# Windowed attention, router gate and shared experts of a language-model tower as one instruction list, with softmax sums divided out before the transposes

**Trace summary.** How to read it: one execution, slowest core, us unless ns; L and a number is a source line. 1 busy time by engine, 2 the same in 40 slices (tenths; PEclk the granted TensorE clock), 3 DMA queues, 4 the chain that set the end, 5 groups by cost and what they waited for, 6 DMA issues and landing times. The chain is left out here.

```text
span 2284.4 us, 42946 instructions
## 1 busy us (share of the span) xinstructions
PE 2099.9 (92%) x16462; PEld 1693.9 (74%) x16462; DVE 1291.7 (57%) x3264; ACT 1015.4 (44%) x3484; POOL 148.8 (7%) x183
## 2 busy tenths in 40 slices
PE   4899999999999999999999779898999899799990
PEld 3688888888888888888888557677777888577770
DVE  4676767676767677676766355555545653122222
ACT  3556566666565666656565224343434211111110
POOL 4000000000000000000000000000000103200005
PEclk8999999999999999999999989999999799799995
DMA  6000000100003000000000030000000100034436
GB/s 168 1 1 2 1 2 2 64 2 1 2 1 137 2 1 2 1 1 2 1 2 1 15 149 1 1 0 0 0 1 1 59 1 11 22 127 156 156 108 122
DMA packets 28541, 75.79 MB, mean 33 GB/s; under 512 B 5821, under 2 KB 18845, under 8 KB 24914
## 3 DMA queue, kind: packets, MB, share of 16 engines
q1 hardware_dynamic: 16722, 58.64, 7.4%
q0 software_dynamic: 3840, 7.44, 2.1%
q10 hardware_dynamic: 7808, 7.34, 0.9%
HBM read 59.68 MB, written 16.78 MB: 33 GB/s over the span
## 5 line engine op out<-in xcount | busy, mean ns | idle before, releaser
L415 ACT ACTIVATE probs<-bank,nmax 128x256 f32<-128x256 f32 x1024 | 475.2, 479 | 415.1 <-DVE nmax L562 415.1
L562 DVE TENSOR_REDUCE nmax<-bank 128x2 f32<-128x512 f32 x512 | 317.8, 683 | 213.1 <-PE bank L294 213.1
L307 PE MATMUL bank<-ident,probs 128*128 128x128 f32 x2048 | 271.9, 276 | 4.0 <-DVE pts L570 4.0
L307 PEld LDWEIGHTS bank<-ident,probs 128*128 128x128 f32 x2048 | 232.4, 141 | 38.5 <-DVE pts L570 21.6
L339 PE MATMUL bank<-yT,weights 128*128 128x256 f32 x1024 | 248.4, 386 | 2.0 <-ACT yT L402 1.1
L351 PE MATMUL bank<-weights,aT 128*128 128x256 f32 x1024 | 232.7, 380 | 2.5 <-DVE aT L618 1.2
L415 ACT ACTIVATION_READ_ACCUMULATOR probs<-bank,nmax 128x1 f32 x1024 | 215.8, 211 | 0.0
L339 PEld LDWEIGHTS bank<-yT,weights 128*128 128x128 f32 x1024 | 184.4, 190 | 39.0 <-ACT aT L438 11.6
L351 PEld LDWEIGHTS bank<-weights,aT 128*128 128x128 f32 x1024 | 189.4, 190 | 26.8 <-DVE aT L618 1.6
L570 DVE COPY pts<-bank 128x512 f32<-128x512 f32 x256 | 172.9, 675 | 38.3 <-PE bank L307 38.2
L1004 ACT ACTIVATE w_probs<-w_bank,w_nmax 128x144 f32<-128x144 f32 x256 | 113.4, 524 | 155.4 <-DVE w_nmax L1160 155.4
(11 more groups left out here) (196 smaller groups left out, 2818.4 us busy)
## 6 DMA issues: line engine op xcount, KB each, us to landing
we<-in_experts SPq DMA_DIRECT2D x16, 1024.0 KB, 5.0
weights<-in_wtok SPq DMA_DIRECT2D x4, 2048.0 KB, 18.4
we<-in_experts SPq DMA_DIRECT2D x16, 512.0 KB, 5.5
expert_rows<-weights SPq DMA_DIRECT2D x10, 512.0 KB
weights<-in_wtok SPq DMA_DIRECT2D x4, 1024.0 KB
xrows<-expert_rows SPq DMA_DIRECT2D x16, 256.0 KB, 5.6
expert_outs<-ye ACTq DMA_DIRECT2D x16, 256.0 KB, 5.8
wqkv<-in_wqkv SPq DMA_DIRECT2D x1, 3072.0 KB, 18.4
```

The lines of the kernel that those rows point to most:

```text
L307: last = pe.transpose(g[:, (NT * x + kb) * P:(NT * x + kb + 1) * P], p[:, x, kb * P:(kb + 1) * P], ident[:])
L415: last = nc.scalar.activation(probs[u % 8][:, x, :], g[:, x * S:(x + 1) * S], ACT.Exp, bias=nmax[j % 2][:, col:col + 1], accum_out=rsum[j ...
L562: nc.vector.tensor_reduce(nmax[j % 2][:, col:col + 2], g[:].rearrange("p (x s) -> p x s", x=2), AX.X, ALU.max, negate=True).then_inc(s_max, 1)
```

**Starting point.**

| what | value |
|---|---|
| median of three runs | 2289.73 us (2285.56 to 2290.01) |
| the profiled execution: its own time, its span | 2286.21 us, 2284.4 us |
| TensorE matmul, busy | 2099.9 us (92%) |
| VectorE, busy | 1291.7 us (57%) |
| ScalarE, busy | 1015.4 us (44%) |
| GpSimd, busy | 148.8 us (7%) |
| mean granted TensorE clock | 0.966 of full speed |
| last encoder matmul ends, first windowed scores start | 1307.7 us, 1347.87 us |
| shared experts on TensorE | 1798.00 to 1998.6 us |
| first transpose of the routed experts | 1999.91 us |

**Task.**

```python
h = emb[x] + _pos_encoding(s, D)              # B, S, D = 8, 256, 256
for l in range(4):                            # encoder: 16 heads of 16, feed-forward 1024
    ...
h = _layer_norm(h, norm_a, norm_b)
# second attention, of _layernorm(h): 16 heads of 64, windows of 128, 16 memory keys in front
h2 = rmsnorm(_layernorm(h), gamma)
q, k, v = jnp.split(h2 @ w_qkv, 3, axis=-1)   # 256 -> 3 x 1024
k = jnp.concatenate([pmk, k], axis=3)         # 144 keys to a window
v = jnp.concatenate([pmv, v], axis=3)
sim = jnp.where(mask, jnp.einsum('bwhid,bwhjd->bwhij', q, k) * scale, -jnp.inf)
attn = jax.nn.softmax(sim, axis=-1)
h = h + jnp.einsum('bwhij,bwhjd->bwhid', attn, v)... @ w_out
# mixture, of _layernorm(h)
logits = flat @ gate_w                        # 2048 tokens, 16 experts, top 2
... each expert keeps its `capacity` = 320 best tokens
shared = mean of 2 swiglu experts (256 -> 512 -> 256) of all tokens
h = h + routed experts + shared
```

**Patch.**

- The attention and the gate with the shared experts become one block, `attention_and_shared`, with one unrolled list of 34 steps in place of the four loop turns. A step `(s, c)` does scores of group G = 4s + c and turns and multiplies group G - 1.
- VectorE multiplies the exponentials (144 x 8 columns) by the reciprocals of their sums before they are turned (`norm_probs`). `r_T`, its copy, the spreading copy and `o_norm` go; ScalarE copies the outputs.
- Units of projection stand at marked places of each step, and normalisation, transposes, logits and choice of the gate for earlier sequences are spread over the steps. Of the shared experts' units, 15 stand in the steps of sequence 7 and after; the other slots follow with the search, which starts at slot 21 of 96. A down unit now takes four slots of half the length.
- The norms of sequences 0 and 1 and the q and k projections of sequence 0 stand in the last jobs of the encoder.
- `pts`, `oT`, `v`, `yn` and `yT` have one buffer instead of two; weights of the first routed experts load where `wqkv` was.

```diff
--- before.py
+++ after.py
+        SECOND = {(JOBS, 0): [("w", "yT", 0), ("w", "q", 0)], (JOBS, 1): [("w", "q", 1), ("w", "q", 2)], (JOBS, 2): [("w", "q", 3)],
+                  (JOBS + 1, 0): [("w", "k", 0)], (JOBS + 1, 1): [("w", "k", 1), ("w", "k", 2), ("w", "k", 3)]}
...
+            def second(u):
+                _, n, i = u
+                g = acquire(pe, u)
+                if n == "yT":
+                    pe.wait_ge(norm.s_yn, 1)
+                    for k in range(KD):
+                        for i in range(NT):
+                            last = pe.transpose(g[:, k * S + i * P:k * S + i * P + P], norm.yn[:, i, k * P:(k + 1) * P], ident[:])
+                    return filled(last, u)
+                if n == "q" and i == 0:
+                    pe.wait_ge(s_w2, 32)
+                    evacuated(pe, ("w", "yT", 0))
+                for x in range(2):
+                    m = "qk".index(n) * CT + 2 * i + x
+                    for k in range(KD):
+                        last = pe.matmul(g[:, x * S:(x + 1) * S], wqkv[:, k, m * P:(m + 1) * P],
+                                         w_yT[:, k, :], start=(k == 0), stop=(k == KD - 1))
+                filled(last, u)
...
+                    if (j, c) == (JOBS + 1, 0):
+                        for u in SECOND[j, c]:
+                            second(u)
...
-def windowed_attention(nc, io, h, ident, wqkv, wout, s_w2, zeros, XS, YS, s_zero, shared_w, s_shared):
-        pts = [sb(f"w_pts{i}", [P, 9, P]) for i in range(2)]
-        oT = [sb(f"w_oT{a}", [P, CT, S]) for a in range(2)]
-        rT = [sb(f"w_rT{i}", [P, 4, P]) for i in range(2)]
...
-                def r_T(grp):
-                    u = (grp // 4, "rT", grp % 4)
-                    g = acquire(pe, t, u)
-                    T["rb_ready"].wait(pe, grp + 1)
-                    for m in range(4):
-                        last = pe.transpose(g[:, m * P:(m + 1) * P], rb[grp % 2][:, 2 * m:2 * m + 2, :], ident[:])
-                    filled(last, u)
...
-                for grp in range(9):
-                    if grp < 8:
-                        scores(grp)
-                    for j in range(4):
-                        if grp >= 1 and j < 3:
-                            turn_probs(grp - 1, j)
-                        if grp >= 2 and j == 1:
-                            pv(grp - 2)
-                        if grp >= 2 and j == 2:
-                            r_T(grp - 2)
-                pv(7)
-                r_T(7)
-                fill(tail)
-                project_out(1, t)
...
-                def recips(grp):
-                    a, i = grp // 4, grp % 4
-                    evacuated(dve, t, (a, "S", 4 * i + 3))
-                    link(nc.vector.reciprocal(rinv[a][:, 8 * i:8 * i + 8], rsum[a][:, 8 * i:8 * i + 8]))
-                    after()
-                    nc.vector.tensor_copy(rb[grp % 2][:], rinv[a][:, 8 * i:8 * i + 8].rearrange("p (n x) -> p n x", x=1)
-                                          .to_broadcast((P, 8, DH2))).then_inc(sems["rb_ready"], 1)
...
-                def o_norm(grp):
-                    a, w, half = grp // 4, (grp % 4) // 2, grp % 2
-                    evacuated(dve, t, (a, "rT", grp % 4))
-                    g = take(dve, t, (a, "o", grp % 4))
-                    release(nc.vector.tensor_tensor(oT[a][:, 4 * half:4 * half + 4, w * P:(w + 1) * P],
-                                                    g[:].rearrange("p (m s) -> p m s", m=4), rT[grp % 2][:],
-                                                    ALU.mult), (a, "o", grp % 4))
...
+def attention_and_shared(nc, io, h, ident, weights, wqkv, wout, norm, normab, gamma, pmk, w_yT, w_qT0, w_kT0,
+                         loads, XS, YS, wsel, slot_u):
...
+    EARLY = 15
+    LAST_X, LAST_LG = 17, 18
+    KEYS_AT = 21
+    SEARCH_AT = KEYS_AT + 1
+    RANK_AT = SEARCH_AT + STEPS
+        pts = sb("w_pts", [P, 9, P])
+        oT = sb("w_oT", [P, CT, S])
...
+        early = {(7, 1, "A"): 0, (7, 1, "B"): 1, (7, 1, "D"): 2, (7, 2, "A"): 3, (7, 2, "B"): 4, (7, 2, "C"): 5,
+                 (7, 3, "A"): 6, (7, 3, "C"): 7, (8, 0, "A"): 8, (8, 0, "B"): 9, (8, 0, "C"): 10, (8, 0, "D"): 11,
+                 (8, 1, "A"): 12, (8, 1, "B"): 13, (8, 1, "D"): 14}
...
+            for s in range(B + 1):
+                for c in range(4 if seq(s) else 2):
+                    G = 4 * s + c
+                    if G < GR:
+                        scores(G)
+                    ahead(s, c, "A")
+                    if c == 0 and seq(s):
+                        project("v", s, 0)
+                    if c in (1, 3) and seq(s + 1):
+                        project("q", s + 1, 0 if c == 1 else 3)
+                    if c == 2 and seq(s + 1):
+                        project("k", s + 1, 1)
+                    if 1 <= G <= GR:
+                        turn_probs(G - 1, 0)
+                        turn_probs(G - 1, 1)
+                    ahead(s, c, "B")
+                    if c == 0 and seq(s):
+                        project("v", s, 1)
+                    if c == 0 and seq(s - 2):
+                        logits(s - 2)
+                    if c in (1, 2) and seq(s + 1):
+                        project("q", s + 1, c)
+                    if c == 3:
+                        project_out(s, 0)
+                    if 1 <= G <= GR:
+                        turn_probs(G - 1, 2)
+                    if c == 0 and G >= 1:
+                        pv(G - 1)
+                    ahead(s, c, "C")
+                    if c == 0 and seq(s):
+                        project("v", s, 2)
+                    if c == 1 and seq(s - 1):
+                        project_out(s - 1, 1)
+                    if c in (2, 3) and seq(s + 1):
+                        project("k", s + 1, c)
+                    if c > 0 and G <= GR:
+                        pv(G - 1)
+                    ahead(s, c, "D")
+                    if c == 0 and seq(s):
+                        project("v", s, 3)
+                    if c == 0 and seq(s + 1):
+                        y_T(s + 1)
+                    if c == 1 and seq(s + 1):
+                        project("k", s + 1, 0)
+                    if c == 3 and seq(s - 1):
+                        x_T(s - 1)
...
+            sps = bank[7]
+            for q in range(EARLY, PAIRS * SLOTS):
+                t, n = divmod(q, SLOTS)
+                if n < 2 * UP:
+                    up(("up", t) + divmod(n, UP))
+                else:
+                    a, m = divmod(n - 2 * UP, 4)
+                    down(t, a, *divmod(m, 2))
+                if q == LAST_X:
+                    x_T(B - 1)
+                if q == LAST_LG:
+                    logits(B - 1)
+                selection(q)
...
+            for s in range(B + 1):
+                for c in range(4 if seq(s) else 2):
+                    G = 4 * s + c
+                    exps(G, 0)
+                    exps(G, 1)
+                    ahead(s, c, "A")
+                    if c == 0:
+                        v_out(s, 0)
+                    if c == 1:
+                        q_out(s + 1, 0)
+                    if c == 3:
+                        q_out(s + 1, 3)
+                    if c != 1 or s < B:
+                        copy_pt(G - 1, 0)
+                    exps(G, 2)
+                    exps(G, 3)
+                    ahead(s, c, "B")
+                    if c == 0:
+                        v_out(s, 1)
+                        logits_out(s - 2)
+                    if c in (1, 2):
+                        q_out(s + 1, c)
+                    copy_pt(G - 1, 2)
+                    if c == 0:
+                        o_out(G - 1)
+                    ahead(s, c, "C")
+                    if c == 0:
+                        v_out(s, 2)
+                    if c == 1:
+                        gate_exp(s - 2)
+                    if c > 0:
+                        o_out(G - 1)
+                    ahead(s, c, "D")
+                    if c == 0:
+                        v_out(s, 3)
+                        y_out(s + 1)
...
+            def norm_probs(G):
+                if G >= GR:
+                    return
+                a = G % 2
+                evacuated(dve, ("S", G, 3))
+                do(nc.vector.reciprocal(rinv[a][:], rsum[a][:]))
+                nc.vector.tensor_tensor(probs[a][:], probs[a][:], rinv[a][:].rearrange("p (e n) -> p e n", e=1)
+                                        .to_broadcast((P, KEYS2, 8)), ALU.mult).then_inc(s_probs, 1)
...
+            for s in range(B + 1):
+                for c in range(4 if seq(s) else 2):
+                    G = 4 * s + c
+                    for j in range(4):
+                        mask_max(G, j)
+                    if c == 2:
+                        k_out(s + 1, 1)
+                    copy_pt(G - 1)
+                    ahead(s, c, "A")
+                    if c == 0:
+                        if s == 0:
+                            normalise(1, 4)
```

(159 more changed lines are left out.)

1331 lines of the change are left out of this document (599 added, 732 removed).

**Estimate beforehand.** The prediction took TensorE to bound the changed stretch, busy 102.28 us of 113 in a turn. Removed transposes (14), the boundaries (13 and 16) and filled idle time (10) summed to 53 us, so 2237 us, range 2208 to 2268 us.

**Outcome.** Run time went down by 3.6%.

The changed kernel took 2204.66 us (median of eight runs, 2199.85 to 2209.52) against 2287.64 us of the kernel before in the same rounds: a ratio of 0.9635, with a 95% interval of 0.9621 to 0.9648. That is 83 us less.

A forecast was written before the change was run, and what follows sets the result against it.

The forecast's parts named there:

- transposes that go: In attention: removed transposes of the reciprocals, 4.9 us of records a turn, occupy about 3.5 us, so 14 us in four turns.
- the start of the attention: At the encoder's end: the first windowed transpose waited 15.06 us for the norm; 13 us counted as gained.
- the gate: After attention: a 5.20 us wait, then 21 us of transposes and logits, costing about half inside attention; 16 us gained.
- idle time inside the attention that gets filled: In the four turns: of some 43 us of TensorE idle time (4 x 10.7), only 10 us comes back.
- TensorE work that disappears: In attention and at its two boundaries: removed transposes and cheaper boundaries together give 43 us.
- ScalarE's chain: In each step: the product waits for a copy behind eight exponentials, 6 us, some 10 us after the step's scores begin.
- Units of the shared experts in the last steps: In attention's last steps, where exponentials run out: 15 early units, 27 us, fill the steps.
- The feared slowdown: In attention: overloaded VectorE and single-buffered copies stretch each sequence by 8 us, giving about 2301 us; chance of slower 0.05.

**Why the forecast was right in direction and wrong in size.**

The change puts attention, gate and shared experts into one instruction list, divides the softmax sums out before the transposes, gives scores banks of their own, and starts the attention inside the encoder. It took 83 us off 2287.64 us; the forecast was 53 us, down to 2237 us. It was the sum of four terms: transposes that go, 14 us; the start of the attention, 13 us; the gate, 16 us; and idle time inside the attention that gets filled, 10 us. The first three came out within 3 us; the fourth was 36 us.

**The main cause.** TensorE limits this part, and it now loses less: a stretch of two sequences took 112.7 us before, of which it lost about 21 us against full rate, and takes 100.9 us, of which it loses about 11. Two things were needed together: the new order of units, and PSUM banks (the eight parts of the memory that TensorE writes its results to) given out to suit it. With the new order kept and the banks shared as before (scores and projections in turn over four banks), the kernel took 2304.34 us, 100 us more than the changed one, although the gains at the start of the attention and at the gate were still in it. With the old order kept and both the division and nearly the banks of the change, it took 2283.86 us, 6 us less than the kernel before beside it. Neither half gives the time; both together give it.

**The transposes of the reciprocals, forecast 14 us.** They occupied 16.1 us of TensorE and are gone. The term was right as work, wrong as a gain of its own: the division alone made the kernel before 6 us slower (2296.78 us), since other waits grew by about as much as the transposes had taken (15.6 us) and the matmuls behind them slowed down. Only with new banks was it worth anything (12 us in the old order). The forecast says nothing of banks, so that this term held is in part luck. In the new order the division was not taken out by a run. "TensorE work that disappears" is time only if nothing else sets the pace of the step.

**The start of the attention, forecast 13 us.** The first windowed transpose waited 15.06 us for the norm, and the forecast left a few us of that for the new block. Measured 14 to 16 us: with the first norms and projections put back into the attention block the kernel took 2220.45 us. Right.

**The gate, forecast 16 us.** Before, 21 us of transposes and logits ran at a granted clock of 0.50 behind a wait of 5.20 us. Spread between other work, they occupy 11.1 us in place of 20.0, and the 6.2 us of waits at this place are gone. That is 15 us, read from the two traces and not tested by a run. Right.

**Filling the idle time inside attention, forecast 10 us: this step failed.** What remains of the 83 us is about 36 us (83 - 16 - 16 - 15). From start to start in the two traces it is made up of about 12 us less of visible waits inside the attention, 12 us less for the scores, 8 us less for the transposes of the probabilities and 6 us less for the q and k projections, with the output projections 2 us slower. So the waits that the profile shows gave about what was forecast, and the other 24 us sat in work that it shows as busy. The forecast went wrong here in two ways: it took ScalarE's chain for too long, and it counted too little idle time.

**ScalarE's chain.** The product of probabilities and values was to wait for a copy behind "eight exponentials of 0.525 + 0.224 us, 6 us", some 10 us after the step's scores begin, so that little of the idle time would come back. On ScalarE, after:

```profile
1492.71 0.52 ACT L1296 ACTIVATE w_probs<-w_bank,w_nmax 128x144 f32<-128x144 f32 x1 [3.24 <-DVE w_nmax L1444]
1493.02 0.21 ACT L1296 ACTIVATION_READ_ACCUMULATOR w_probs<-w_bank,w_nmax 128x1 f32 x1
1493.08 0.52 ACT L1296 ACTIVATE w_probs<-w_bank,w_nmax 128x144 f32<-128x144 f32 x1
...
1496.20 0.24 ACT L1296 ACTIVATION_READ_ACCUMULATOR w_probs<-w_bank,w_nmax 128x1 f32 x1
1496.51 0.60 ACT L1320 ACTIVATE weights<-w_bank 128x512 f32<-128x512 f32 x1
1497.00 0.27 ACT L1306 ACTIVATE w_pts<-w_bank 128x128 f32<-128x128 f32 x1
```

From one exponential's start to the next it is 0.37 us, not 0.75: durations of neighbours overlap. Eight of them, with a copy of about half a microsecond between, are done 3.7 us after the first began, and the last copy of the probabilities ends 6.6 us after the scores start at 1490.68. The product begins at 1498.24, straight behind its neighbours. In this step TensorE never waits, and it takes 9.46 us. Over all 32 groups the feared wait does occur, 11 times, but it comes to 9.2 us in all. The profile before already held the check: ScalarE was busy 45.28 us in a turn with eight groups, and eight times 6 us would have been 48 us for exponentials alone.

The Trainium skill, page "Perfetto Trace Analysis", section "Optimizing Scalar/DVE Operations", gives engine-busy times for the fixed overhead of a ScalarE instruction and says that "profiled instruction latency is about twice this", since the second half overlaps with the next instruction. Read as a rule for the whole instruction, which goes further than the page, an estimate for exponential and sum together is half of 0.749 us, some 0.37 us; this trace has 0.37 us.

**The idle time itself was undercounted.** The forecast read it off as "102.28 us of 113" busy, 10.7 us of idle time in a turn of two sequences. At the rates that the same matmuls reach elsewhere in the traces (1.73 us for eight projections, 1.18 us for sixteen scores, 0.11 us for a transpose) the turn held 91.7 us of work, so by this estimate 21 us were lost: half of that sat inside "busy", as stretched scores, slower transposes and matmuls at half clock. After, by the same estimate, two sequences lose 10.7 us of 100.9. The Trainium skill warns on the page "Perfetto Trace Analysis", section "Identifying the Most-Contended Engine", that matmul busy share is no good measure of how close a kernel is to its limit. Its reason is that pipelined instructions look smaller in the trace; here the share read too high, 91% where by the estimate 81% was work.

**Units of the shared experts in the last steps** were to bring most of the 10 us. Without them the kernel took 2207.18 us, about 2 us more. That step was wrong too: they moved, and filled little.

**The feared slowdown, VectorE overloaded in the third step of a sequence,** exists but is small. On VectorE the gate's choice runs into the next step:

```profile
1504.81 0.19 DVE L1530 TENSOR_TENSOR keys<-lwork,score 128x32 f32<-128x32 f32 x1
1504.92 0.46 DVE L1442 TENSOR_TENSOR w_bank<-w_bank,mask 128x288 f32<-128x288 f32 x1
```

The scores it masks began at 1500.14 us. The exponentials behind them come late, they hold the bank that the output projection wants, and TensorE waits 2.64 us. That happens four times at this length and once at 1.29 us, 11.9 us in all, where 8 us to a sequence were feared.

**What stays open.** How the gain of the new order divides between the places of the units in a step and the one list that runs on over the ends of the old loop turns was not separated by a run. As an estimate from the trace before, the 26.3 us from the last output projection of a turn on (1453.06 to 1479.35) lost 5.7 us of the turn's 21, so the turn's end is the smaller part. What the single buffers cost or gave was not tested either.

**What to carry to other kernels.**

Read the cost of an instruction in a chain from start to start, or check a sum of durations against the engine's busy time in the same stretch. Count what TensorE loses against the rate that the same matmuls reach where nothing holds them, since bank waits of half a microsecond and halved clock count as busy. When work is reordered around PSUM, give out banks for the new order: ask of each unit who read its bank last and how far that reader is behind; an order and its banks have to be judged together, and each alone may lose.

**What the runs showed of the hardware.**

- Behind a short wait of TensorE the granted clock is often at half, but not always. The eight matmuls of 256 columns behind such waits took 2.94 us (after 1.50 us, new order with shared banks) and 3.44 us (after 2.26 us, in the kernel before), against 1.73 us, so that the wait cost 1.2 to 1.7 us more than its length. Of 25 waits of 1.50 to 1.72 us in the kernel with the new order and shared banks, 14 were followed by a granted clock of 0.50 to 0.61 over the next 3.5 us and 11 by 1.00. In the changed kernel a wait of 2.64 us was followed by a clock of 1.00 once (sixteen matmuls at 0.22 us each) and by 0.53 another time (0.32 us each). What decides it is not shown here. Over stretches of 102 us the mean was 0.98 in the changed kernel and 0.88 in the one with shared banks.
- In the second half of GpSimd's 32 scattering transfers TensorE's matmuls of the shared experts come singly or in pairs, with gaps put down to "issue". After, this lasts from 1866 to 1893 us, 19 us after the first transfer was issued: 27 us hold 20 matmuls, at a mean granted clock of 0.60, where 20 at full rate take 4.3 us. Before, it is 21 matmuls in 27 us (1938 to 1965 us). So some 22 us are lost, before and after alike:

```profile
1866.44 0.47 PE L1175 MATMUL w_bank<-xT_all,weights 128*128 128x256 f32 x1 [0.34 <-issue]
1868.53 0.59 PE L1175 MATMUL w_bank<-xT_all,weights 128*128 128x256 f32 x2 [1.62 <-issue]
1871.33 1.01 PE L1175 MATMUL w_bank<-xT_all,weights 128*128 128x256 f32 x2 [2.20 <-issue]
```

The cause of these gaps was not tested.
